# ScalarE writes the attention mask into the score banks; FFN hidden units in chunks of 114, 114 and 113

## The diff under test

ScalarE copies the mask into the score bank, and the first score product then adds to it; the mask product on TensorE is left out there. This is done for half 1 of every attention unit (19 times) and for half 0 where unit e-2 is WHOLE and e is at least 3 (12 times), so for 31 of 38 banks. On ScalarE the copy of half 1 stands behind `probs_kept(n - 1, 0)` and ahead of `key_squares(n, 1)`; that of half 0 stands behind the three GELUs and ahead of `queries_kept(n, 0)` and `keys_kept(n, 0)`.

What was last done to a bank must let the products add to what ScalarE wrote. So the probabilities' transposes into a bank start it once, the gate products add (`start=not part`) into bank 0 after the transposed normalised tokens, which move to its last 128 columns, and the 341 hidden units are cut into 114, 114 and 113, where they were 128, 128 and 85. Bias and weight tables follow the new cut.

The diff; the calls of `mask_seeded` stand in the same two places in every unrolled pass.

```diff
@@ -30,7 +30,7 @@
 W = 32
 NK = 2 * W
 FI = 341
-FCH = [(0, 128), (128, 128), (256, 85)]
+FCH = [(0, 114), (114, 114), (228, 113)]
 OWN = 512
 OT = OWN // P
 FIRST_CORE = 319
@@ -287,7 +287,7 @@
         prt = (bank(5), bank(6))
         yp = tuple(ps[:, BANK * b:BANK * b + 2 * BANK] for b in (1, 6))
         xwp, op = bank(2)[:, 0:2 * P], bank(4)[:, 0:P]
-        x2p, xnp, w2p = bank(6)[:, 0:P], bank(0)[:, 0:P], bank(3)[:, 0:P]
+        x2p, xnp, w2p = bank(6)[:, 0:P], bank(0)[:, 3 * P:], bank(3)[:, 0:P]
         hgp, hap = bank(0)[:, 0:3 * P], bank(1)[:, 0:3 * P]
         nl_y = bank(6)[:, P:P + 1]
         FIRST_OUT = 0
@@ -347,6 +347,7 @@
                                                  sem("t_x2T"), sem("a_xa"))
         g_init, v_edge, v_maskh = sem("g_init"), sem("v_edge"), sem("v_maskh")
         t_fin, a_fin = sem("t_fin"), sem("a_fin")
+        a_seed = [sem("a_seed%d" % h) for h in range(2)]
 
         names = ("t_xw t_x2 t_xn t_hg t_ha t_w2 a_xw a_xnT a_gel0 a_gel1 a_gel2 a_lnq a_rsq a_lnv a_rsv v_xb v_nx v_rs v_st v_rl "
                  "v_lnx v_h0 v_h1 v_h2 v_xa g_tab").split()
@@ -405,6 +406,14 @@
 
         def packed(e):
             return KIND[e] == UPPER
+
+        def seeded(e, h):
+
+            return full(e) and (h == 1 or e >= 3 and KIND[e - 2] == WHOLE)
+
+        def mask_written(eng, e, h):
+
+            eng.wait_ge(a_seed[h], sum(seeded(k, h) for k in range(e + 1)))
 
         def low(e):
 
@@ -810,6 +819,13 @@
                     last = tr(o[:, P * p:P * p + P], i[:, P * p:P * p + P])
                 return last
 
+            def transposed_side_by_side(o, i, n):
+
+                for p in range(n):
+                    last = mm(o[:, P * p:P * p + P], i[:, P * p:P * p + P], ident[:, :], is_transpose=True,
+                              start=(p == 0), stop=True, skip_group_check=(p > 0))
+                return last
+
             def keys_by_channel(e, h):
                 if live(e):
                     need(pe, "g_kn%d" % h, e)
@@ -853,8 +869,11 @@
                     b = blocks(e)
                     o = 2 * NK * tile(e) + NK * b[0]
                     n = NK * len(b)
-                    mm(sc[h][:, 0:PR // 2 * n].rearrange("p (a k) -> p a k", a=PR // 2), identh[:, :],
-                       maskh[:, o:o + n][:, None, :].broadcast_to([P, PR // 2, n]), start=True, stop=False)
+                    if seeded(e, h):
+                        mask_written(pe, e, h)
+                    else:
+                        mm(sc[h][:, 0:PR // 2 * n].rearrange("p (a k) -> p a k", a=PR // 2), identh[:, :],
+                           maskh[:, o:o + n][:, None, :].broadcast_to([P, PR // 2, n]), start=True, stop=False)
                     for p in range(PR // 2):
                         for w in range(2 * b[0], 4):
                             o = n * p + NK * (w // 2 - b[0])
@@ -862,7 +881,7 @@
                                 q0 = 64 * (w % 2) + W * k
                                 last = mm(sc[h][q0:q0 + W, o:o + NK], Q3[part, p, W * w:W * w + W],
                                           K3[part, p, W * w:W * w + NK], start=False,
-                                          stop=(p == PR // 2 - 1 and w >= 2))
+                                          stop=(p == PR // 2 - 1 and w >= 2), skip_group_check=seeded(e, h))
                     last.then_inc(S["t_sc%d" % h], 1)
 
             def probs_by_key(e, h):
@@ -875,7 +894,8 @@
                     if h == 1:
                         need(pe, "v_lnx", e - 1)
                         need(pe, "a_QT0", e + 1)
-                    transposed(prt[h], half_of(pr, e, h), PR // 4 * len(blocks(e))).then_inc(S["t_pT%d" % h], 1)
+                    transposed_side_by_side(prt[h], half_of(pr, e, h), PR // 4 * len(blocks(e)))\
+                        .then_inc(S["t_pT%d" % h], 1)
 
             def values(e, h):
 
@@ -946,7 +966,8 @@
                 c = low(e)
                 for j, (k0, kn) in enumerate(FCH):
                     w = slot(e) * 2 * FI + part * FI + k0
-                    last = mm(o[0:kn, P * j + c:P * j + P], w1b[:, w:w + kn], xnT[:, c:], start=True, stop=True)
+                    last = mm(o[0:kn, P * j + c:P * j + P], w1b[:, w:w + kn], xnT[:, c:], start=not part, stop=True,
+                              skip_group_check=bool(part))
                 last.then_inc(S[done], 1)
 
             def gate(e):
@@ -1372,6 +1393,23 @@
                     n = 256 * len(blocks(e))
                     A(half_of(pT, e, h)[:, 0:n], prt[h][:, 0:n], ACT.Copy).then_inc(S["a_pT%d" % h], 1)
 
+            def mask_seeded(e, h):
+
+                if seeded(e, h):
+                    if h == 0:
+                        need(act, "t_hg", e - 2)
+                        need(act, "a_gel0", e - 2)
+                        need(act, "a_gel1", e - 2)
+                        need(act, "a_gel2", e - 2)
+                    else:
+                        need(act, "t_pT0", e)
+                        need(act, "a_pT0", e)
+                    b = blocks(e)
+                    o = 2 * NK * tile(e) + NK * b[0]
+                    n = NK * len(b)
+                    A(sc[h][:, 0:PR // 2 * n].rearrange("p (a k) -> p a k", a=PR // 2),
+                      maskb[:, o:o + n][:, None, :].broadcast_to([P, PR // 2, n]), ACT.Copy).then_inc(a_seed[h], 1)
+
             def values_kept(e, h):
                 if full(e):
                     need(act, "t_y%d" % h, e)
@@ -1454,6 +1492,7 @@
                 keys_kept(n - 1, 1)
                 queries_kept(n - 1, 1)
                 probs_kept(n - 1, 0)
+                mask_seeded(n - 1, 1)
                 if n:
                     key_squares(n, 1)
                 variance_root(n - 2)
@@ -1466,6 +1505,7 @@
                 gelu(n - 2, 0)
                 gelu(n - 2, 1)
                 gelu(n - 2, 2)
+                mask_seeded(n, 0)
                 queries_kept(n, 0)
                 keys_kept(n, 0)
                 probs_kept(n - 1, 1)
@@ -1481,6 +1521,7 @@
             queries_kept(15, 1)
             keys_kept(15, 1)
             probs_kept(15, 0)
+            mask_seeded(15, 1)
             key_squares(16, 1)
             variance_root(14)
             values_kept(15, 0)
...
```

More of the change, by code:

```diff
@@ L1493, in _ @@
             gelu(14, 2)
+            mask_seeded(16, 0)
             queries_kept(16, 0)
@@ L1506, in _ @@
             probs_kept(16, 0)
+            mask_seeded(16, 1)
             key_squares(17, 1)
@@ L1516, in _ @@
             gelu(15, 0)
+            mask_seeded(17, 0)
             queries_kept(17, 0)
@@ L1530, in _ @@
             probs_kept(17, 0)
+            mask_seeded(17, 1)
             variance_root(16)
@@ L1540, in _ @@
             gelu(16, 2)
+            mask_seeded(18, 0)
             queries_kept(18, 0)
@@ L1552, in _ @@
             probs_kept(18, 0)
+            mask_seeded(18, 1)
             key_squares(19, 1)
@@ L1562, in _ @@
             gelu(17, 0)
+            mask_seeded(19, 0)
             queries_kept(19, 0)
@@ L1572, in _ @@
             probs_kept(19, 0)
+            mask_seeded(19, 1)
             variance_root(18)
```

## The program it belongs to

```python
def local_attention(q, k, v):            # 16 heads of 64, windows of 32 tokens
    # each window of 32 queries sees its own 32 keys and the 32 before
    mask = (it < jb) | (it > jb + w) | (jb == -1)
    sim = einsum('bhwie,bhwje->bhwij', bq, bk2) * QK_SCALE
    sim = where(mask, -finfo.max, sim)
    return einsum('bhwij,bhwje->bhwie', softmax(sim, -1), bv2)

def ffn_layer(x, g, bln, W1, b1, W2, b2):   # 341 hidden units
    hg = (layernorm(x) * g + bln) @ W1 + b1  # 2 * 341 columns
    a, gate = split(hg, 2, -1)
    return a * gelu(gate) @ W2 + b2

for i in range(6):
    x = attn_layer(shift_tokens(x), ...) + x
    x = ffn_layer(shift_tokens(x), ...) + x
```

## Where the time went without the edit

| what | before |
|---|---|
| median of 3 runs | 456.31 us (456.03 to 456.55) |
| the profiled execution, its own time | 454.78 us |
| its span on the slowest core | 452.7 us (cores: 448.1 to 452.7) |
| granted TensorE clock, mean by core | 0.981 to 0.992 |
| TensorE busy (PE) | 424.6 us, 94% |
| VectorE busy | 344.9 us, 76% |
| ScalarE busy | 302.0 us, 67% |
| GpSimd busy | 226.9 us, 50% |

### One profiled run, no edit

How to read it: one execution, slowest core, us unless ns; L and a number is a source line. 1 busy time by engine, 2 the same in 40 slices (tenths; PEclk the granted TensorE clock), 3 DMA queues, 4 the chain that set the end, 5 groups by cost and what they waited for, 6 DMA issues and landing times.

```text
span 452.7 us, 13020 instructions; the slowest of 8 cores (448.1 to 452.7 us)
## 1 busy us (share of the span) xinstructions
PE 424.6 (94%) x4721; PEld 319.3 (71%) x4721; DVE 344.9 (76%) x880; ACT 302.0 (67%) x570; POOL 226.9 (50%) x225
## 2 busy tenths in 40 slices
PE   8989999888999997989999999999999999999886
PEld 8755677575678766558677777777776777677666
DVE  3656574558689777869889898789888888789734
ACT  1457645635587785647787877876787777777664
POOL 0300301145764845665864955665954855655600
PEclk9999999969999998989999999999999999999999
DMA  6876412000003000004000040002100100000000
GB/s 164 257 215 181 143 57 101 1 2 0 5 12 96 1 1 2 5 10 130 13 3 10 6 141 3 1 15 80 62 3 2 48 1 3 1 4 1 2 1 19
DMA packets 20620, 20.41 MB, mean 45 GB/s; under 512 B 6735, under 2 KB 17742, under 8 KB 19790
## 3 DMA queue, kind: packets, MB, share of 16 engines
q1 hardware_dynamic: 20126, 19.25, 14.7%
q10 hardware_dynamic: 432, 0.33, 0.4%
HBM read 19.37 MB, written 0.20 MB: 43 GB/s over the span
## 4 chain that ended last, share of the span: by engine, by line
PE 55%; issue 17%; POOL 12%; DVE 10%; ACT 4%; DVEq 0%; POOLq 0%; ACTq 0%
PE ps L544 10%; PE ps L758 9%; PE ps L921 6%; PE ps L660 5%; PE ps L863 5%; POOL arena L2171 4%; PE ps L899 4%; PE ps L550 3%; POOL arena L2192 3%; PE ps L949 3%; POOL arena L2184 3%; PE ps L637 3%; PE ps L684 2%; PE ps L978 2%; DVE arena L1802 2%
## 5 line engine op out<-in xcount | busy, mean ns | idle before, releaser
L544 PE MATMUL ps<-ident,arena 128*128 128x128 f32 x475 | 77.0, 285 | 13.6 <-DVE arena L1918 5.1
L544 PEld LDWEIGHTS ps<-ident,arena 128*128 128x128 f32 x475 | 55.5, 145 | 33.0 <-issue 8.6
L758 PE MATMUL ps<-wqk,xa 128*128 128x512 f32 (+1 forms) x156 | 76.4, 617 | 0.0
L921 PE MATMUL ps<-arena,wvo 128*128 128x128 f32 (+1 forms) x608 | 74.5, 276 | 1.1 <-ACT arena L1381 1.1
L2184 POOL TENSOR_TENSOR arena<-arena,small 128x512 f32<-128x512 f32 x34 | 35.5, 1043 | 74.5 <-DVE small L1844 74.5
L921 PEld LDWEIGHTS ps<-arena,wvo 128*128 128x128 f32 x608 | 70.9, 192 | 2.6 <-ACT arena L1381 2.2
L2177 POOL TENSOR_TENSOR arena<-arena 128x512 f32<-128x512 f32 x40 | 50.8, 1270 | 9.1 <-DVE arena L1812 9.0
L2201 POOL TENSOR_TENSOR arena<-arena,small 128x512 f32<-128x512 f32 (+1 forms) x38 | 36.2, 953 | 36.5 <-DVE small L1886 35.8
L2171 POOL TENSOR_TENSOR arena<-arena 128x512 f32<-128x512 f32 x34 | 43.2, 1270 | 20.2 <-DVE arena L1802 19.7
L2192 POOL TENSOR_TENSOR arena<-arena,small 128x512 f32<-128x512 f32 x40 | 41.7, 1043 | 6.1 <-DVE small L1844 5.1
L1373 ACT ACTIVATE arena<-ps 128x512 f32<-128x512 f32 (+1 forms) x38 | 21.0, 553 | 31.7 <-PE ps L544 31.6
(11 more groups left out here) (179 smaller groups left out, 810.6 us busy)
## 6 DMA issues: line engine op xcount, KB each, us to landing
wqk<-in_L_ffn_Wqkv SPq DMA_DIRECT2D x6, 1024.0 KB, 6.5
w1b<-in_L_ffn_W SPq DMA_DIRECT2D x6, 341.0 KB, 7.5
arena<-in_L_attn_x SPq DMA_DIRECT2D x4, 256.0 KB, 5.9
KT<-values_by_channel SPq DMA_DIRECT2D x2, 512.0 KB, 10.3
KT<-in_L_ffn_Wo SPq DMA_DIRECT2D x2, 512.0 KB, 9.4
arena<-values_by_channel SPq DMA_DIRECT2D x2, 512.0 KB, 6.5
arena<-in_L_ffn_Wo SPq DMA_DIRECT2D x2, 512.0 KB, 8.1
w2b<-in_L_ffn_W SPq DMA_DIRECT2D x12, 64.0 KB
```

Source lines behind the costliest of these rows:

```text
L544: return nc.tensor.transpose(o, i, ident[0:n, 0:n])
L758: return mm(o, tokens_in(e, 0)[:, c:], wqk[:, w:w + 512], start=True, stop=True)
L921: last = mm(op[:, c:].rearrange("p (w q) -> p w q", q=W), wvo[:, o:o + P], of_head(j), start=(h == FIRST_OUT and j == 0), stop=(h != FIRST ...
```

## Measured

Change in run time: +0.64%.

| | before | after |
|---|---|---|
| median of 20 runs each | 455.47 us | 458.62 us |
| ratio, 95% interval | | 1.0064 (1.0037 to 1.0091) |
| profiled execution, its own time | 454.78 us | 457.13 us |
| its span, by core | 448.1 to 452.7 us | 451.1 to 455.3 us |
| TensorE busy | 424.6 us | 417.8 us |

What follows compares the result with a forecast made beforehand. The prediction took a loop of waits through several engines, no engine alone, to bound the kernel. It summed 456.3 + 4.8 + 0.6 = 461.7 us, took about half the delay, and forecast 459.0 us, range 452.5 to 462.5.

Steps and rivals of the forecast that it cites:

- no engine alone bounds the passes: In the repeated stretch, a loop through several engines sets the pace, although TensorE is 94% busy.
- their 9.3 us: On TensorE, the 31 mask products at 0.30 us each: the gain if the kernel were purely TensorE-bound.
- The second half: Half 1, 19 copies ahead of the key squares: normalisation and what follows come 0.25 us later each, 4.8 us lost.
- The score products that finish 0.30 us earlier win nothing: In half 1, the earlier scores gain nothing, as the maximum over them on VectorE comes about 0.25 us later.
- The first half: Half 0, 12 copies ahead of the queries' and keys' copies: 0.05 us lost each, 0.6 us in all.
- the keys' copy would end the wait: In half 0, products start after the keys' copy, at about 252.6 for 252.55, so the wait uses up the 0.30 us.
- The discount to "about half": Over the whole kernel, only about half the summed delay was counted, the rest taken up elsewhere: 459.0 us, not 461.7 us.

Runs made afterwards that it cites:

- the filler in the changed kernel: The changed kernel plus one unread 128x512 bf16 product in TensorE's idle time ahead of the normalised tokens' transpose, units 0 to 17: 461.45 us, ratio 1.0110 to before.

## Review

### Why the direction was right, and which step of the forecast was wrong

The kernel became slower by 0.64% (1.0037 to 1.0091), 2.9 us; 2.7 us had been forecast (459.0 us from 456.3). In the profiled execution the slowest core took 455.3 us for 452.7 us, and its loss comes out of four terms. The main ones are two. First, passes got longer, 17.92 us for 17.74 where ScalarE writes both halves: a core of after without a late stretch (one at 1.2 GHz behind 205 us) or a standstill reached the scores of the last unit 1.1 us later than one of before with the same early stretch (418.61 for 417.54 us). Second, TensorE stood still for 1.28 us in the middle of 64 score products, and went on 1.57 us behind the landing of a block of instructions, at 197.5 us, which had landed by 194.4 us on the cores that didn't stand still; that cost 1.6 us, and no core of before had it. The other two are of the clock and cancel within 0.1 us: a stretch of 3.4 us at 1.2 GHz at 350 us, worth 1.6 us, is new, and the one at 197 us that the slowest core of before had is gone, which gave 1.5 us back (its two stages from the scores at 181.97 us to those at 209.87 us took 27.90 us, on a core without it 26.39 us). By these terms it should have lost 2.8 us; it lost 2.6 us.

That no engine alone bounds the passes: right. TensorE lost 6.8 us of work and the kernel got slower. With the 31 products gone and nothing in their place the kernel was 3.1 us faster, a third of their 9.3 us. Of the 6.8 us, 6.6 us came back as waits for the normalised tokens (11.7 us for 5.1).

The second half, forecast as the costly one (0.25 us each, 4.8 us in all): this term was mis-sized. The mask copy did push the key squares and VectorE's reduction of them (L1826) back, but the normalisation step behind them (L1851) began only 0.14 us later (10.71 for 10.57 us behind the half 0 scores). "The score products that finish 0.30 us earlier win nothing" was wrong too: the maximum over the scores (L1866, after L1915) had been waiting for them (it began 0.22 us behind VectorE's operation ahead of it before, 0.12 us after), and 0.10 us of it came back. Net: 0.04 us. With ScalarE writing half 1 alone the pass was 17.77 us. In the last unit the copy was in the way by itself: its half 1 scores waited 1.36 us for the mask copy, where the mask product had waited 0.67 us for the copy ahead.

The first half, forecast at 0.05 us each, because the keys' copy would end the wait: this is the step that failed. The keys' copy came when forecast (251.96, forecast 251.85), but what was held up was the transposes of the probabilities. They write the bank that the queries' copy reads (bank 6), and the queries' copy stood behind the mask copy as well. TensorE idled 0.18 us ahead of them until that copy was done, the score products queued behind them, and the stretch from the key transposes to the scores took 2.06 us for 1.91. With ScalarE writing half 0 alone the pass was 17.89 us; with the mask copy moved behind the queries' copy it was 17.58 us, shorter than before. The longer pass is not the whole loss there either: with half 0 alone a core without late stretches and standstills took 0.3 us more than before, the kernel 2.7 us more.

The clock was no term of the forecast. For the change itself its net share is small: the mean granted clock of the eight profiled cores was 0.985 before and 0.986 after, and over all timed runs the changed kernel's is 0.001 lower, which at 1.6 us for a stretch of 3.4 us, or 0.0038 of the mean clock, is an estimate of 0.4 us of the 2.4 us that the mean core lost. Where it is large is the kernel with the mask copy behind the queries' copy: its pass was 0.16 us shorter than before, yet it was 0.88% slower, with 15 late stretches and a mean clock of 0.980 for 0.986. An unread product per pass in TensorE's idle time took those 15 to 1 and gave 2.7 us of the mean core back. The Trainium skill, TensorE: Matmul & The Clock Gate, section HAM oscillation, reckons the loss as the time at the lower clock times 1 - 1.2/2.4, an estimate of 1.7 us for 3.4 us; the trace, with 1.6 us, agrees.

The wait for instructions was no term of the forecast either, and it sits on the slowest cores, which make the time. With ScalarE writing half 0 alone the slowest core (457.6 us) had stood still for 2.98 us, with the mask copy behind the queries' copy (459.5 us) for 1.00 and 2.47 us, with the filler in the changed kernel (457.8 us) for 3.44 us. It is not the mask copy that brings it: with all products kept and only the rest of the change in, two cores had it too, for 1.37 and 1.61 us.

So the total came out near by luck: the second half was put too dear, the first too cheap, and the standstills and the clock were left out. The discount to "about half" was a guess, and no run bears it out.

What stays open: why a block of instructions came late on some cores and not on others, and how often it does. Timed runs show only spans and clocks. Among cores at a granted clock of 0.989 those of before took 450.1 to 452.5 us (median 450.7), those of after 450.8 to 455.2 us (median 451.2, a quarter of them above 453.2), which fits standstills on a part of the cores but does not show them. No run took the standstills away with the change left in, so their share of the 2.9 us is read from one profiled execution and not tested. Nor is it shown what makes the clock fall: two cores of after had the same wait of 1.26 us and the same busy time as the cores with a stretch at 346 us, and kept 2.4 GHz. The filler in the changed kernel itself kept 2.4 GHz from 205 to 425 us, but the kernel took 461.45 us, 1.1% over before, with standstills of 1.6 to 3.4 us at 198 us and stretches at 1.2 GHz right behind them.

The new cut, which looks odd, costs nothing: with all products kept and the rest of the change in, the ratio was 1.0009 (0.9976 to 1.0042). The Trainium skill, PSUM — Partial Sum Buffer, section PSUM: the matmul accumulator, says that whether a product adds or overwrites is kept per column and group of 32 partitions, and that ScalarE's writes don't touch it; a chunk of 113 or 114 rows reaches all four such groups, one of 85 only three. No run here shows what the old cut would do.

### What to carry to other kernels

Before work is moved from the busiest engine, follow the loop of waits for one pass, and for a copy put ahead of others list every reader of the banks that those others free, not only the one that ended the wait before. A few tenths of work taken off TensorE in a pass that something else ends turn into idle time. Before a difference under 1% is put down to the schedule, compare both traces core by core in two more things: where each core had its stretches at 1.2 GHz over the whole span, and whether TensorE stood still in the middle of products that wait for nothing. Look at the slowest core first, and then at cores that had neither.

### What the runs showed of the hardware

TensorE was granted 1.2 GHz with no long pause ahead of it: in the 17 us before one such fall it was busy for 15.71 us, and its longest wait was 1.26 us. The same kernel's core 2, busy for 15.71 of 17 us around the same wait, kept 2.4 GHz, as did the kernel before, busy for 16.07 us with a longest wait of 0.93 us.

TensorE can run out of instructions in straight code: 39 times in the traces of nine kernels, and not once in that of before, it stood still for 0.40 to 4.02 us between score products that wait for nothing, and each time it went on 1.23 to 1.57 us after a block of 16 KB had landed on the queue q8, of kind "instruction".

A ScalarE copy from SBUF into a PSUM bank, 128x512 fp32, took 0.60 us, as long as one from PSUM to SBUF.
